# Reordering TensorE's and VectorE's work in the first slot of each batch of a cross-attention kernel

## The chip, the core and the metric

The kernel runs on one core of one Trainium2 chip. The metric is the time of one execution in device microseconds. TensorE (PE in the profile, with its weight loads as PEld), VectorE (DVE), ScalarE (ACT), GpSimd (POOL) and SyncE (SP, which issues the DMAs) run their own instruction streams and meet only at semaphores.

## What is computed

```python
x_q = einsum('oc,bcn->bno', w_qk, y)            # 32 batches, C = 256 channels, N = 1024 points
x_k = einsum('oc,bcn->bon', w_qk, x)
x_v = einsum('oc,bcn->bon', w_v, x) + b_v
energy = einsum('bnc,bcm->bnm', x_q, x_k)       # 1024 x 1024 for each batch
attention = softmax(energy, axis=-1)
attention = attention / (1e-07 + attention.sum(axis=1, keepdims=True))
x_r = einsum('bcn,bnm->bcm', x_v, attention)
x_r = relu(einsum('oc,bcn->bon', w_t, x - x_r) + b_t)
return x + x_r
```

All in fp32. Each number is split into a high and a low part (`_hi`, `_lo`), and every product is three matmuls (high x high, high x low, low x high), each 128 x 128 by 128 x 512.

## The kernel before

The program is software-pipelined by hand over the 32 batches. The order on each engine is the order in which its code is written, and every dependence is a semaphore wait written out.

For a batch, the 1024 energy rows are eight tiles of 128 rows, taken two at a time in four **slots** (t = 0 to 3; r = 0, 1 are the two tiles of a slot). The two tiles are one 2 x 2 block product, done in the seven-product way of Strassen's scheme: functions `p1` to `p7`, three matmuls each, into the four banks of `row_a` and `row_b` (`bank_a`, `bank_e` and `bank_c`, `bank_b`). In a slot ScalarE copies intermediate sums out to `ev` between the products: `copy_b` three times (S1 after p1, U2 after p6, U3 after p7, since p6 and p7 go on adding to the same bank) and `copy_e` once (after p5, before p3 adds to the same bank). p6 waits for the copy of S1, p7 for that of U2, p3 for `copy_e`. `row_a_done` says that tile 0 of the slot is complete, `row_b_done` (at p4) that tile 1 is.

Then, for each tile, VectorE adds the parts and takes the row's extremum (`energy_out`, L427, writing `p_sb` and `neg_max`), ScalarE takes the exponential (`exponent`, L296), VectorE takes the reciprocal of the row's sum (`row_inverse`, L435) and adds the scaled row to the column sums (`column_sum`, L442 and L445), ScalarE writes the scaled row's high part (`p_high`, L304) and VectorE its low part (`p_low`, L452). In the slot after, TensorE adds z x p into `pv` (`pv_pass`, L693), three passes for each of the two tiles; pass n covers both channel halves mt = 0, 1 of `pv`.

The end of a batch lies in the first slot of the next one (`first_pair`, for batches 1 to 31; batch 0 has `very_first_pair`). There TensorE adds W x to `pv` in four quarters of six matmuls each (`w_half`, L669: k = 0, 1 for the channel half mt = 0, k = 2, 3 for mt = 1, `w_done` at the second of each half), and VectorE's `finish(b - 1, mt)` (L496) takes the result of one channel half out of `pv` into `res`, with the relu and the addition of x. `finish` signals `out_ready`. Three things wait for it: SyncE's store of `res`, the load of the next x that stands behind that store in SyncE's queue, and the first `pv_pass` of the new batch, in the second slot, which overwrites `pv`: its first matmul waits for `finish` of mt = 0, its third for that of mt = 1.

Before the change the first slot of a batch runs on TensorE as p1, W0, p6, p5, W1, p7, p3, p2 (`row_a_done`), p4, W2, W3, and on VectorE as finish 0, energy_out of tile 0 and 1, row_inverse 0, column_sum 0, finish 1, row_inverse 1, column_sum 1, p_low 0, p_low 1. The second slot begins on TensorE with p1, p5, p2, p6 and the first `pv_pass`; on ScalarE with the copy of S1, which stands behind the first slot's exponentials and the first p_high.

Of the kernel before, what the change touches and what calls it, by code (L numbers as in the profile page):

```python
# [35 lines left out]
def xattn_kernel(nc: bass.Bass, x: bass.AP, y: bass.AP, w_qk: bass.AP, w_v: bass.AP, b_v: bass.AP,  # L36
                 w_t_T: bass.AP, b_t: bass.AP, out: bass.AP):
    B, C, N = x.shape
    KT = C // P
    NT = N // P  # L40
    NP = NT // 2
    NH = N // BANK
# [9 lines left out]
    with ctx:  # L52
# [3 lines left out]
        def sem(name):  # L56
            return ctx.enter_context(nc.semaphore(name))
# [53 lines left out]
        b_done, e_done, row_a_done, row_b_done = sem("b_done"), sem("e_done"), sem("row_a_done"), sem("row_b_done")  # L111
# [260 lines left out]
        def _(dve):  # L372
            setup_steps = [0]

            def setup(ins):

                setup_steps[0] += 1
                ins.then_inc(setup_dve, 1)
                dve.wait_ge(setup_dve, setup_steps[0])
# [28 lines left out]
            def z_low(b, h):  # L408
                dve.wait_ge(z_hi_done, 2 * b + h + 1)
                rows = slice(h * NP, (h + 1) * NP)  # L410
                src = (row_b, row_a)[h][:, :] if b > 0 else pv[:, h, :]
                nc.vector.tensor_tensor(z_lo[:, rows, :], src.rearrange("p (t o) -> p t o", t=NP),
                                        z_hi[:, rows, :].bitcast(FP32), ALU.subtract).then_inc(z_lo_done, 1)

            def energy_out(b, t, r):
                j = 2 * t + r
                if r == 0:
                    dve.wait_ge(row_a_done, NP * b + t + 1)
                    dve.wait_ge(b_copied, 3 * (NP * b + t) + 2)
                else:  # L420
                    dve.wait_ge(row_b_done, NP * b + t + 1)
                    dve.wait_ge(b_copied, 3 * (NP * b + t) + 3)
                    dve.wait_ge(e_copied, NP * b + t + 1)
                if b > 0 or t > 0:
                    dve.wait_ge(acc_done, NT * b + j - 1)
                    dve.wait_ge(p_lo_done, NT * b + j - 1)
                nc.vector.tensor_tensor_reduce(out=p_sb[r][:, :], in0=(row_a, row_b)[r][:, :],  # L427
                                               in1=ev[:, 2 * r:2 * r + 2, :].rearrange("p k n -> p (k n)"),
                                               scale=1.0, scalar=BIG, op0=ALU.add, op1=ALU.min,
                                               accum_out=neg_max[:, j:j + 1]).then_inc(max_done, 1)  # L430

            def row_inverse(b, t, r):
                j = 2 * t + r
                dve.wait_ge(exp_done, NT * b + j + 1)
                nc.vector.reciprocal(row_inv[:, j:j + 1], row_sum[:, j:j + 1]).then_inc(inv_done, 1)  # L435

            def column_sum(b, t, r):
                j = 2 * t + r
                inv = row_inv[:, j:j + 1]
                dve.wait_ge(inv_done, NT * b + j + 1)  # L440
                if j == 0:
                    nc.vector.tensor_scalar(colsum[:, :], p_sb[r][:, :], inv, None, ALU.mult).then_inc(acc_done, 1)  # L442
                else:
                    dve.wait_ge(acc_done, NT * b + j)
                    nc.vector.scalar_tensor_tensor(out=colsum[:, :], in0=p_sb[r][:, :], scalar=inv,  # L445
                                                   in1=colsum[:, :], op0=ALU.mult,
                                                   op1=ALU.add).then_inc(acc_done, 1)

            def p_low(b, t, r):
                j = 2 * t + r  # L450
                dve.wait_ge(p_hi_done, NT * b + j + 1)
                nc.vector.scalar_tensor_tensor(out=p_lo[r][:, :], in0=p_sb[r][:, :], scalar=row_inv[:, j:j + 1],  # L452
                                               in1=p_hi[r][:, :].bitcast(FP32), op0=ALU.mult,
                                               op1=ALU.subtract).then_inc(p_lo_done, 1)
# [4 lines left out]
            def turn(b):  # L459
                dve.wait_ge(acc_done, NT * (b + 1))  # L460
                nc.vector.transpose(turn_buf[:, :].rearrange("p (t q) -> p t q", q=Q),
                                    colsum[:, :].rearrange("p (t q) -> p t q", q=Q)).then_inc(turned, 1)
                dve.wait_ge(turned, b + 1)
                nc.vector.tensor_reduce(s_part[:, 0, :], turn_buf[:, :].rearrange("p (t q) -> p t q", q=Q), AX.X,  # L464
                                        ALU.add).then_inc(s_parted, 1)
                dve.wait_ge(s_parted, b + 1)
                for q in range(1, P // Q):
                    move(s_part[0:Q, q, :], s_part[q * Q:(q + 1) * Q, 0, :]).then_inc(s_gathered, 1)
# [22 lines left out]
            def finish(b, mt):  # L491
                dve.wait_ge(w_done, KT * b + mt + 1)
                dve.wait_ge(x_biased, KT * b + mt + 1)
                if b > 0:
                    dve.wait_ge(out_stored[mt], DMA * b)
                nc.vector.scalar_tensor_tensor(out=res[:, mt, :], in0=pv[:, mt, :], scalar=neg_bias[:, mt:mt + 1],  # L496
                                               in1=x_sb[b % 2][:, mt, :], op0=ALU.max,
                                               op1=ALU.add).then_inc(out_ready, 1)
# [15 lines left out]
                                               op0=ALU.max, op1=ALU.add).then_inc(out_ready, 1)  # L514

            def pair(b, t):
                if t == 0 and b > 0:
                    finish(b - 1, 0)
                energy_out(b, t, 0)
                energy_out(b, t, 1)  # L520
                if t == 0 and b == 0:
                    z_low(0, 0)
                if t == 1 and b == 0:
                    setup(nc.vector.tensor_copy(wtT_hi[:, :, :], wtT_sb))
                    setup(nc.vector.tensor_tensor(wtT_lo[:, :, :], wtT_sb, wtT_hi[:, :, :].bitcast(FP32),
                                                  ALU.subtract))
                row_inverse(b, t, 0)
                column_sum(b, t, 0)
                if t == 0 and b == 0:
                    z_low(0, 1)  # L530
                if t == 0 and b > 0:
                    finish(b - 1, 1)
                row_inverse(b, t, 1)
                column_sum(b, t, 1)
                if b == B - 1 and t == NP - 1:
                    turn(b)
                p_low(b, t, 0)
                p_low(b, t, 1)
# [53 lines left out]
        def _(pe):  # L592
# [6 lines left out]
            def product(dst, t, ya, gb, start):  # L599
                for n, (a, g) in enumerate(((y_hi, gx_hi), (y_hi, gx_lo), (y_lo, gx_hi))):  # L600
                    last = nc.tensor.matmul(dst, a[:, ya, rows_of(t)], g[:, gb, :], start=start and n == 0,  # L601
                                            stop=n == 2, skip_group_check=not start)
                return last
# [11 lines left out]
            def p6(b, t):  # L615
                if t == 0:
                    pe.wait_ge(t_lo_done, 2 * b + 1)
                pe.wait_ge(b_copied, 3 * (NP * b + t) + 1)
                product(bank_b, t, Y_S2, B_T2N, False).then_inc(b_done, 1)
# [14 lines left out]
            def p3(b, t):  # L634
                if t == 0:
                    pe.wait_ge(gx_lo_done, 3 * b + 3)
                pe.wait_ge(e_copied, NP * b + t + 1)
                return product(bank_e, t, Y_S4, B_N22, False)

            def p2(b, t):  # L640
                return product(bank_a, t, Y_A12, B_N21, True)

            def p4(b, t):
                product(bank_c, t, Y_A22, B_T4, True).then_inc(row_b_done, 1)
# [29 lines left out]
            def w_half(b, par, k):  # L674
                mt, h = k // NH, k % NH
                if h == 0:
                    pe.wait_ge(scaled, KT * b + mt + 1)
                last = w_block(par, mt, h)
                if h == NH - 1:
                    last.then_inc(w_done, 1)  # L680
# [30 lines left out]
            def first_pair(b, par):  # L711
                p1(b, 0)
                w_half(b - 1, 1 - par, 0)
                p6(b, 0)
                p5(b, 0)
                w_half(b - 1, 1 - par, 1)
                p7(b, 0)
                p3(b, 0)
                p2(b, 0).then_inc(row_a_done, 1)
                p4(b, 0)  # L720
                w_half(b - 1, 1 - par, 2)
                w_half(b - 1, 1 - par, 3)

            def next_pair(b, t, first=False):
                p1(b, t)
# [102 lines left out]
```

## Time and profile before

| | us |
|---|---|
| median of three runs | 1870.97 |
| the three runs | 1871.37, 1868.31, 1870.97 |
| the profiled execution, time | 1869.64 |
| the profiled execution, span from first to last instruction | 1867.7 |
| TensorE busy in it | 1859.1 |
| VectorE busy | 1506.9 |
| ScalarE busy | 1300.3 |
| GpSimd busy | 780.5 |

The time is the span and the 1.9 us around it. The granted TensorE clock is 0.999 of 2.4 GHz over the span. Matmuls overlap in the pipeline: one of 512 columns has a record of 0.39 us, while the next one starts much sooner, so what a group of them costs is read from the distances between starts.

### The profile page before, as it was taken

The page shows a single profiled execution, that of the slowest core. Times are in us where ns is not written, and L with a number is a line of the kernel's source. Part 1 is how long each engine was busy: PE and PEld are TensorE (multiplying, and loading weights), DVE is VectorE, ACT ScalarE, POOL GpSimd, SP SyncE. Part 2 cuts the span into 40 slices and gives each one's busy share as a digit, 9 for nine tenths or more (in the row PEclk, how much of TensorE's full clock was granted, in tenths as well). Part 3 has the DMA queues.
Part 4 walks back from the last instruction along what each step waited for, and adds up shares of the span by engine and source line. Part 5 has one row for each costly group of instructions (what it writes and reads, how often), then busy time and mean ns, then how long its engine had stood idle before and what let it go on. Part 6 is the DMA issues. An engine that isn't in the chain of part 4 may idle for free.

```text
span 1867.7 us, 26374 instructions
## 1 busy us (share of the span) xinstructions
PE 1859.1 (100%) x8884; PEld 1562.4 (84%) x8884; DVE 1506.9 (81%) x2036; ACT 1300.3 (70%) x1793; POOL 780.5 (42%) x415
## 2 busy tenths in 40 slices
PE   9999999999999999999999999999999999999999
PEld 7888888888888888888888888888888888888887
DVE  6888787887877878878778788787787877877878
ACT  6677766677666776667766677766677666776664
POOL 4542444533444334444244452444533444424430
PEclk9999999999999999999999999999999999999999
DMA  3111111011120111111111111111011111111100
GB/s 107 46 46 46 68 67 64 26 45 68 67 68 25 61 49 67 68 45 45 45 67 68 53 37 45 67 68 67 23 54 59 68 67 35 55 45 68 68 12 34
DMA packets 33947, 101.92 MB, mean 55 GB/s; under 512 B 4209, under 2 KB 4977, under 8 KB 33905
## 3 DMA queue, kind: packets, MB, share of 16 engines
q1 hardware_dynamic: 33360, 101.46, 15.7%
q8 instruction: 13, 0.21, 0.0%
q14 instruction: 30, 0.24, 0.0%
q10 hardware_dynamic: 544, 0.00, 0.0%
HBM read 67.90 MB, written 33.55 MB: 54 GB/s over the span
## 4 chain that ended last, share of the span: by engine, by line
PE 96%; DVE 2%; ACT 1%; issue 0%; DMA 0%; SPq 0%; DVEq 0%
PE pv L693 36%; PE row_b L601 19%; PE row_a L601 14%; PE pv L669 9%; PE row_a L661 5%; PE row_b L661 5%; PE row_a L652 4%; PE row_b L652 4%; DVE colsum L445 0%; DMA x_sb<-x 0%; DVE p_sb L427 0%; DVE p_lo L452 0%; PE pv L661 0%; DVE gx_lo L387 0%; DVE s_part L464 0%
## 5 line engine op out<-in xcount | busy, mean ns | idle before, releaser
L201 POOL TENSOR_TENSOR y_lo<-y_raw,y_hi 128x896 fp32r<-128x896 f32 x128 | 279.1, 2202 | 567.5 <-ACT y_hi L258 378.4
L452 DVE SCALAR_TENSOR_TENSOR p_lo<-p_sb,row_inv,p_hi 128x1024 fp32r<-128x1024 f32 x256 | 329.4, 1288 | 96.7 <-ACT p_hi L304 96.7
L287 ACT ACTIVATE ev<-row_b 128x512 f32<-128x512 f32 x384 | 228.5, 595 | 195.1 <-PE row_b L601 195.1
L186 POOL TENSOR_TENSOR x_lo<-x_sb,x_hi 128x1024 fp32r<-128x1024 f32 x63 | 152.5, 2422 | 447.1 <-ACT x_hi L246 447.1
L296 ACT ACTIVATE p_sb<-p_sb,neg_max 128x1024 f32<-128x1024 f32 x256 | 295.1, 1154 | 46.8 <-DVE neg_max L427 42.7
L304 ACT ACTIVATE p_hi<-p_sb,row_inv 128x1024 fp32r<-128x1024 f32 x256 | 292.4, 1142 | 32.8 <-PE pv L693 30.7
L445 DVE SCALAR_TENSOR_TENSOR colsum<-p_sb,row_inv,colsum 128x1024 f32<-128x1024 f32 x224 | 289.6, 1293 | 8.5 <-DVE row_inv L435 0.6
L693 PE MATMUL pv<-p_lo,z_hi 128*128 128x512 f32 x1024 | 273.9, 389 | 0.5 <-DVE p_lo L452 0.5
L693 PE MATMUL pv<-p_hi,z_hi 128*128 128x512 f32 x1024 | 273.9, 389 | 0.0
L693 PE MATMUL pv<-p_hi,z_lo 128*128 128x512 f32 x1024 | 273.7, 389 | 0.0
L693 PEld LDWEIGHTS pv<-p_lo,z_hi 128*128 128x128 f32 x1024 | 192.0, 188 | 41.1 <-DVE p_lo L452 1.3
L693 PEld LDWEIGHTS pv<-p_hi,z_hi 128*128 128x128 f32 x1024 | 192.2, 188 | 40.2
L693 PEld LDWEIGHTS pv<-p_hi,z_lo 128*128 128x128 f32 x1024 | 192.2, 188 | 39.9
L427 DVE CUSTOM_DVE_ANT_0 p_sb<-row_a,ev 128x1024 f32<-128x1024 f32 x128 | 156.5, 1223 | 70.0 <-PE row_a L601 65.0
L601 PE MATMUL row_b<-gx_hi,y_hi 128*128 128x512 f32 x512 | 203.2, 397 | 3.6 <-ACT ev L287 1.8
L601 PE MATMUL row_b<-gx_lo,y_hi 128*128 128x512 f32 x512 | 199.8, 390 | 0.0
L601 PE MATMUL row_b<-gx_hi,y_lo 128*128 128x512 f32 x512 | 199.6, 390 | 0.0
L427 DVE CUSTOM_DVE_ANT_0 p_sb<-row_b,ev 128x1024 f32<-128x1024 f32 x128 | 156.5, 1223 | 10.9 <-PE row_b L601 10.8
L211 POOL TENSOR_TENSOR gx_lo<-ev,gx_hi 128x1024 fp32r<-128x1024 f32 x63 | 150.4, 2409 | 1.3 <-ACT gx_hi L276 1.3
L601 PE MATMUL row_a<-gx_hi,y_hi 128*128 128x512 f32 x384 | 150.1, 391 | 0.0
L601 PE MATMUL row_a<-gx_lo,y_hi 128*128 128x512 f32 x384 | 149.9, 390 | 0.0
L601 PE MATMUL row_a<-gx_hi,y_lo 128*128 128x512 f32 x384 | 149.8, 390 | 0.0
(128 smaller groups left out, 3592.5 us busy)
## 6 DMA issues: line engine op xcount, KB each, us to landing
x_sb<-x SPq DMA_DIRECT2D x64, 512.0 KB, 4.1
out<-res SPq DMA_DIRECT2D x62, 512.0 KB, 2.9
y_raw<-y SPq DMA_DIRECT2D x64, 256.0 KB, 3.6
y_raw<-y SPq DMA_DIRECT2D x32, 512.0 KB, 3.7
out<-res SPq DMA_DIRECT2D x4, 256.0 KB, 2.0
res<-w_qk SPq DMA_DIRECT2D x1, 256.0 KB, 3.6
res<-w_t_T SPq DMA_DIRECT2D x1, 256.0 KB, 7.3
res<-w_v SPq DMA_DIRECT2D x1, 256.0 KB, 7.4
```

The lines of the kernel that those rows point to most:

```text
L186: nc.gpsimd.tensor_tensor(x_lo[par][:, kt, :], x_sb[par][:, kt, :], x_hi[par][:, kt, :].bitcast(FP32), ALU.subtract).then_inc(x_lo_done, 1)
L201: nc.gpsimd.tensor_tensor(y_lo[:, :, cols], y_raw[:, 1:8, cols], y_hi[:, :, cols].bitcast(FP32), ALU.subtract).then_inc(y_lo_done, 1)
L287: nc.scalar.activation(ev[:, to, :], bank_b, ACT.Copy, scale=scale).then_inc(b_copied, 1)
L296: nc.scalar.activation(p_sb[r][:, :], p_sb[r][:, :], ACT.Exp, scale=-1.0, bias=neg_max[:, j:j + 1], accum_out=row_sum[:, j:j + 1]).then_in ...
L304: nc.scalar.activation(p_hi[r][:, :], p_sb[r][:, :], ACT.Copy, scale=row_inv[:, j:j + 1]).then_inc(p_hi_done, 1)
L427: nc.vector.tensor_tensor_reduce(out=p_sb[r][:, :], in0=(row_a, row_b)[r][:, :], in1=ev[:, 2 * r:2 * r + 2, :].rearrange("p k n -> p (k n) ...
L445: nc.vector.scalar_tensor_tensor(out=colsum[:, :], in0=p_sb[r][:, :], scalar=inv, in1=colsum[:, :], op0=ALU.mult, op1=ALU.add).then_inc(ac ...
L452: nc.vector.scalar_tensor_tensor(out=p_lo[r][:, :], in0=p_sb[r][:, :], scalar=row_inv[:, j:j + 1], in1=p_hi[r][:, :].bitcast(FP32), op0=AL ...
L601: last = nc.tensor.matmul(dst, a[:, ya, rows_of(t)], g[:, gb, :], start=start and n == 0, stop=n == 2, skip_group_check=not start)
L661: last = nc.tensor.matmul(dst[:, i * C:(i + 1) * C], v[par][:, kt, rows_of(h * NP + i)], w[:, kt, :], start=(kt == 0 and n == 0), stop=(kt ...
L669: last = nc.tensor.matmul(pv[:, mt, cols_of(h)], w[:, kt, rows_of(mt)], v[par][:, kt, cols_of(h)], start=False, stop=(kt == KT - 1 and n = ...
L693: last = nc.tensor.matmul(pv[:, mt, cols_of(h)], z[:, j, rows_of(mt)], p[r][:, cols_of(h)], start=(t + r + n == 0), stop=(t == NP - 1 and ...
```

## The change

TensorE: in `first_pair` the second quarter of W x goes from between p5 and p7 to behind p4, so that one quarter (k = 0) stays among the products and three stand behind them; p2 moves into its place, and `row_a_done` is signalled by p3, which now completes `row_a`. VectorE: `finish(b - 1, 0)` goes from the front of the slot to behind the first column sum, and `finish(b - 1, 1)` from behind the first column sum to behind the second. No instruction is added or removed. The streams of ScalarE, GpSimd and SyncE are the same.

```diff
             def pair(b, t):
-                if t == 0 and b > 0:
-                    finish(b - 1, 0)
                 energy_out(b, t, 0)
                 energy_out(b, t, 1)
...
                 if t == 0 and b > 0:
-                    finish(b - 1, 1)
+                    finish(b - 1, 0)
                 row_inverse(b, t, 1)
                 column_sum(b, t, 1)
+                if t == 0 and b > 0:
+                    finish(b - 1, 1)
...
                 w_half(b - 1, 1 - par, 0)
                 p6(b, 0)
                 p5(b, 0)
-                w_half(b - 1, 1 - par, 1)
+                p2(b, 0)
                 p7(b, 0)
-                p3(b, 0)
-                p2(b, 0).then_inc(row_a_done, 1)
+                p3(b, 0).then_inc(row_a_done, 1)
                 p4(b, 0)
-                w_half(b - 1, 1 - par, 2)
-                w_half(b - 1, 1 - par, 3)
+                for k in range(1, KT * NH):
+                    w_half(b - 1, 1 - par, k)
```

On TensorE, the first slot of a batch from behind p5 on, before. L601 is a product's matmul, L669 one of a W quarter; the rows are W1, p7 (which waits for the copy of U2) and the first of p3 (which waits for `copy_e`):

```order
L669 MATMUL pv<-x_hi,wtT_hi 128x512
L669 MATMUL pv<-x_hi,wtT_lo 128x512
L669 MATMUL pv<-x_lo,wtT_hi 128x512
L669 MATMUL pv<-x_hi,wtT_hi 128x512
L669 MATMUL pv<-x_hi,wtT_lo 128x512
L669 MATMUL pv<-x_lo,wtT_hi 128x512
L601 MATMUL row_b<-gx_hi,y_hi 128x512 [waits b_copied,t_lo_done]
L601 MATMUL row_b<-gx_lo,y_hi 128x512
L601 MATMUL row_b<-gx_hi,y_lo 128x512
L601 MATMUL row_a<-gx_hi,y_hi 128x512 [waits e_copied,gx_lo_done]
```

The same place after the change, from behind p5 on: p2, p7, p3 and the first of p4.

```order
L601 MATMUL row_a<-gx_hi,y_hi 128x512
L601 MATMUL row_a<-gx_lo,y_hi 128x512
L601 MATMUL row_a<-gx_hi,y_lo 128x512
L601 MATMUL row_b<-gx_hi,y_hi 128x512 [waits b_copied,t_lo_done]
L601 MATMUL row_b<-gx_lo,y_hi 128x512
L601 MATMUL row_b<-gx_hi,y_lo 128x512
L601 MATMUL row_a<-gx_hi,y_hi 128x512 [waits e_copied,gx_lo_done]
L601 MATMUL row_a<-gx_lo,y_hi 128x512
L601 MATMUL row_a<-gx_hi,y_lo 128x512
L601 MATMUL row_b<-gx_hi,y_hi 128x512
```

p7, p3 and p4 each stand closer behind p5, and `row_a` is complete with the ninth matmul behind p5, where it was the fifteenth.

On VectorE, the first slot of a batch before, from the front (L427 with `row_a` is energy_out of tile 0, with `row_b` of tile 1; L496 is finish):

```order
L496 SCALAR_TENSOR_TENSOR res<-pv,neg_bias,x_sb 128x1024 [waits x_biased,w_done]
L427 ISA p_sb,neg_max<-row_a,ev 128x1024 [waits acc_done,p_lo_done,b_copied,row_a_done]
L427 ISA neg_max 128x1
L427 ISA p_sb,neg_max<-row_b,ev 128x1024 [waits acc_done,e_copied,p_lo_done,b_copied,row_b_done]
L427 ISA neg_max 128x1
L435 RECIPROCAL row_inv<-row_sum 128x1 [waits exp_done]
L442 TENSOR_SCALAR colsum<-p_sb,row_inv 128x1024 [waits inv_done]
L496 SCALAR_TENSOR_TENSOR res<-pv,neg_bias,x_sb 128x1024 [waits x_biased,w_done]
L435 RECIPROCAL row_inv<-row_sum 128x1 [waits exp_done]
L445 SCALAR_TENSOR_TENSOR colsum<-p_sb,row_inv,colsum 128x1024 [waits acc_done,inv_done]
L452 SCALAR_TENSOR_TENSOR p_lo<-p_sb,row_inv,p_hi 128x1024 [waits p_hi_done] x2
```

The same slot on VectorE after the change:

```order
L427 ISA p_sb,neg_max<-row_a,ev 128x1024 [waits acc_done,p_lo_done,b_copied,row_a_done]
L427 ISA neg_max 128x1
L427 ISA p_sb,neg_max<-row_b,ev 128x1024 [waits acc_done,e_copied,p_lo_done,b_copied,row_b_done]
L427 ISA neg_max 128x1
L435 RECIPROCAL row_inv<-row_sum 128x1 [waits exp_done]
L442 TENSOR_SCALAR colsum<-p_sb,row_inv 128x1024 [waits inv_done]
L496 SCALAR_TENSOR_TENSOR res<-pv,neg_bias,x_sb 128x1024 [waits x_biased,w_done]
L435 RECIPROCAL row_inv<-row_sum 128x1 [waits exp_done]
L445 SCALAR_TENSOR_TENSOR colsum<-p_sb,row_inv,colsum 128x1024 [waits acc_done,inv_done]
L496 SCALAR_TENSOR_TENSOR res<-pv,neg_bias,x_sb 128x1024 [waits x_biased,w_done]
L452 SCALAR_TENSOR_TENSOR p_lo<-p_sb,row_inv,p_hi 128x1024 [waits p_hi_done] x2
```

Each finish stands one stretch later: the first behind energy_out of both tiles and the first column sum, the second directly ahead of p_low.

## Rows read from the trace of the kernel before

**Rows 1.** The page, part 1: busy us (share of the span) and instructions.
```profile
PE 1859.1 (100%) x8884; PEld 1562.4 (84%) x8884; DVE 1506.9 (81%) x2036; ACT 1300.3 (70%) x1793; POOL 780.5 (42%) x415
```
**Rows 2.** The chain that ended last: start us, us, what; one batch's end.
```profile
933.97 5.44 PE pv L693 x24
939.40 2.87 PE row_b L661 x24
```
**Rows 3.** The waits: engine, line, releaser: us in total, times, longest us.
```profile
PEld row_b L601 <- ACT ev L287: 10.4, 33, 1.6
```
**Rows 4.** TensorE's timeline: start us, us, instruction; first slot and the next batch's.
```profile
945.00 0.40 PE L601 MATMUL row_b<-gx_hi,y_hi 128*128 128x512 f32 x1
...
951.64 0.39 PE L601 MATMUL row_a<-gx_hi,y_lo 128*128 128x512 f32 x1
...
957.08 0.39 PE L601 MATMUL row_a<-gx_hi,y_lo 128*128 128x512 f32 x1
957.31 0.49 PE L601 MATMUL row_b<-gx_hi,y_hi 128*128 128x512 f32 x1
957.64 0.39 PE L601 MATMUL row_b<-gx_lo,y_hi 128*128 128x512 f32 x1
...
1002.60 0.40 PE L601 MATMUL row_b<-gx_hi,y_hi 128*128 128x512 f32 x1
```
**Rows 5.** TensorE's weight loads at p6 of the second slot (idle before in brackets).
```profile
956.86 0.19 PEld L601 LDWEIGHTS row_a<-gx_hi,y_lo 128*128 128x128 f32 x1
957.30 0.19 PEld L601 LDWEIGHTS row_b<-gx_hi,y_hi 128*128 128x128 f32 x1 [0.25 <-ACT ev L287]
```
**Rows 6.** ScalarE's timeline of the same stretch.
```profile
947.95 0.60 ACT L287 ACTIVATE ev<-row_b 128x512 f32<-128x512 f32 x1 [1.24 <-PE row_b L601]
948.64 0.60 ACT L291 ACTIVATE ev<-row_a 128x512 f32<-128x512 f32 x1
950.71 0.60 ACT L287 ACTIVATE ev<-row_b 128x512 f32<-128x512 f32 x1 [1.47 <-PE row_b L601]
951.20 1.14 ACT L250 ACTIVATE x_sb<-x_sb,bias 128x1024 f32<-128x1024 f32 x1
953.34 1.16 ACT L296 ACTIVATE p_sb<-p_sb,neg_max 128x1024 f32<-128x1024 f32 x1 [0.99 <-DVE neg_max L427]
...
955.63 1.14 ACT L304 ACTIVATE p_hi<-p_sb,row_inv 128x1024 fp32r<-128x1024 f32 x1
956.67 0.57 ACT L287 ACTIVATE ev<-row_b 128x512 f32<-128x512 f32 x1
```
**Rows 7.** VectorE's timeline of the same stretch.
```profile
950.03 1.28 DVE L496 SCALAR_TENSOR_TENSOR res<-pv,neg_bias,x_sb 128x1024 f32<-128x1024 f32 x1 [2.55 <-PE pv L669]
952.07 1.22 DVE L427 CUSTOM_DVE_ANT_0 p_sb<-row_a,ev 128x1024 f32<-128x1024 f32 x1 [0.76 <-PE row_a L601]
...
954.61 0.17 DVE L435 RECIPROCAL row_inv<-row_sum 128x1 f32<-128x1 f32 x1 [0.17 <-ACT p_sb L296]
954.81 0.75 DVE L442 TENSOR_SCALAR colsum<-p_sb,row_inv 128x1024 f32<-128x1024 f32 x1
955.48 1.28 DVE L496 SCALAR_TENSOR_TENSOR res<-pv,neg_bias,x_sb 128x1024 f32<-128x1024 f32 x1
956.68 0.15 DVE L435 RECIPROCAL row_inv<-row_sum 128x1 f32<-128x1 f32 x1
956.87 1.29 DVE L445 SCALAR_TENSOR_TENSOR colsum<-p_sb,row_inv,colsum 128x1024 f32<-128x1024 f32 x1
958.07 1.28 DVE L452 SCALAR_TENSOR_TENSOR p_lo<-p_sb,row_inv,p_hi 128x1024 fp32r<-128x1024 f32 x1
```
**Rows 8.** SyncE's queue, ScalarE, page part 6: an x load, its first reader, its landing time.
```profile
951.94 0.38 SPq L144 DMA_DIRECT2D x_sb<-x  x1
...
968.98 1.05 ACT L246 ACTIVATE x_hi<-x_sb 128x1024 fp32r<-128x1024 f32 x1
...
x_sb<-x SPq DMA_DIRECT2D x64, 512.0 KB, 4.1
```

## The prediction

> **What bounds the kernel now.** The page's busy line is read first: TensorE is busy 1859.1 of 1867.7 us, VectorE 1506.9 [rows 1]. So the time is TensorE's stream, and an edit that removes no TensorE work can win only what that stream loses between matmuls. The busy line can't show that loss, because records overlap: a 512-column matmul is recorded with 0.39 us [rows 4], while 24 in an unbroken row take 5.44 us, 0.2267 us each, and 24 of 256 columns take 2.87 us, 0.1196 each [rows 2]. A middle batch has 228 of the first kind (84 in the products, 96 in pv, 24 in W x, 24 in the projection of x by g) and 48 of the second: 228 x 0.2267 + 48 x 0.1196 = 57.43 us. From the first matmul of one batch to that of the next it is 1002.60 - 945.00 = 57.60 us [rows 4]. TensorE loses 0.17 us a batch, no more; over the 31 batches that have this first slot that is 5.3 us, the ceiling of any gain.
>
> The timeline tells where. From matmul 0 (945.00) to matmul 29 of the batch (951.64) it should be 6.57 us and is 6.64: 0.07 go in small pieces at the front. From there to matmul 54 (957.31) 25 steps take 5.67 us, which is 25 x 0.2267: nothing is lost. Matmul 54 is the first of p6 in the second slot, and the next one starts 0.33 us later, not 0.227: 0.10 us lost [rows 4]. The weight load at that place names the cause: 0.25 us of idle time, ended by ScalarE's copy into ev [rows 5]. The waits list has that pair 33 times, 10.4 us [rows 3]; 31 of them fit the 31 batches. p6 waits for the copy of S1, which ran 956.67 to 957.24, straight behind p_high (955.63), the two exponentials (the first at 953.34) and, before these, energy_out of tile 0 on VectorE (952.07) [rows 6, 7]. That started on `row_a_done`, 0.43 us after the last p2 matmul started (951.64) [rows 4, 7]. So the lost 0.10 us hangs on the time at which `row_a` is complete.
>
> **The change part by part.** *TensorE.* Six W matmuls leave the stretch ahead of `row_a_done`: its last matmul is number 23 of the batch, not 29. 6 x 0.2267 = 1.36 us earlier: energy_out of tile 0 starts at 952.07 - 1.36 = 950.71. The number of matmuls is the same, so the moved quarter itself costs nothing.
>
> *The copies.* The cover between p5 and p3 falls from nine matmuls to six. With 0.07 lost at the front, matmul n starts at 945.07 + 0.2267 n. p7 is now matmul 18: 949.15. The copy of U2 ends at 947.95 + 0.60 = 948.55. p3 is number 21: 949.83; `copy_e` ends at 949.24 [rows 6]. How long ahead must a copy end? The one row with a loss says it: it ended at 957.24, p6 was due at 957.31 and in effect came 0.10 later, 0.17 behind the copy's end. So p7 could go at 948.72 and p3 at 949.41: 0.43 and 0.42 us to spare, cost nothing. Without that spare, each 0.1 us would cost 3.1 us over 31 batches.
>
> *ScalarE.* The copy of U3 starts 0.43 behind p7's last matmul (number 20, 949.60): 950.03. x_bias follows at the pace of rows 6 (0.49 later, 1.14 long) and ends at 951.66. The first exponential starts 1.27 behind energy_out [rows 6, 7]: 951.98, so x_bias is no hindrance by 0.32. The second is 1.15 later, p_high ends at 955.63 + 1.14 - 1.36 = 955.41. From there ScalarE is free and the copy of S1 waits only for its p1: last p1 matmul number 47, 955.72, + 0.43, copy of 0.60 until 956.75, + 0.17 = 956.92, and p6 is due at 957.31. **The 0.10 us go, with 0.39 to spare.**
>
> *VectorE.* The offsets from energy_out 0 are read off rows 7: row_inverse +2.54, column_sum +2.74, the next instruction +3.41, a finish takes 1.20 to the next start (955.48 to 956.68), column sum 1 starts 0.19 behind its reciprocal and hands on 1.20 later (956.87 to 958.07). From 950.71: column_sum 0 at 953.45, finish 0 at 954.12 (W1, number 32, is done at 952.32 + 0.39 = 952.71: ready), row_inverse 1 at 955.32, column sum 1 at 955.51, finish 1 at 956.71 (W3, number 44, done at 955.44: ready), ending 957.99, p_low 0 at 957.91. That was 958.07, so p_low is not later. VectorE's 0.76 us of idle time ahead of energy_out, and what stood ahead of that, are filled.
>
> *Who waits for the finishes.* finish 0 ends at 955.40 (before: 951.31) and finish 1 at 957.99 (before: 956.76) [rows 7]. The first pv_pass is due at number 57, 957.99, and its third matmul, which waits for finish 1, at number 59, 958.45. By the 0.17 above it could go at 958.16: **0.29 us to spare, the thinnest cover of the change.** The store of res and the x load behind it in SyncE's queue go some 4 us later for the first half: an x load was issued at 951.94, takes 4.1 us to land and is first read at 968.98 [rows 8]: 8 us remain. GpSimd has no instruction that waits for any of these.
>
> *Sum.* -0.10 us x 31 = -3.1 us. The 0.07 us at the front of the slot lie ahead of every moved instruction and stay; their bounds are 0 and 0.07 x 31 = 2.2 us, and I take 0, since matmuls 0 to 14 are the same. After that p6, pv_pass and all that follows come 0.10 earlier together, since every later wait is relative to TensorE's stream or ends early enough. Against the profiled execution: 1869.64 - 3.1 = 1866.5. That lies 1.3 us under the median of the three runs; against the median it is 1870.97 - 3.1 = 1867.9. I give **1867.6**, nearer to the median, as that is of more runs.
>
> *A page against the rows.* The Trainium skill, "Perfetto Trace Analysis", section Identifying the Most-Contended Engine, holds that TensorE's matmul busy share misjudges the headroom and that the busy share of the weight loads is one of the better measures. By the weight loads the wait is worth its 0.25 us of idle time [rows 5], an estimate of 7.8 us over 31 batches. The distances between matmul starts show only 0.10 us of it lost, since a weight load normally starts one matmul ahead; the busy share agrees with the page in so far as 100% says nothing of these 5 us.
>
> **The rivals.** *A, slower: finish 1 comes too late.* It now stands behind two energy rows, two column sums and finish 0 in one unbroken row on VectorE. If anything there or ahead of it runs more than 0.29 us longer than the rows say, TensorE waits at the third matmul of pv_pass, once a batch; the gain is used up at 0.39 us, and each 0.1 us beyond costs 3.1 us. The worst end is that energy_out 0 does not move at all: finish 1 then ends at 959.35, TensorE goes at 959.52 instead of 958.45, 1.07 us x 31 - 3.1 = +30 us, 1900. A middle case is 0.6 us late, 0.31 - 0.10 = 0.21 a batch: +6.5 us, 1876. Against it: every duration is of the same instruction in the same stretch, and no row shows VectorE slowed by its neighbours. *B, no gain: the cover of the copies fails.* The Trainium skill, same page, section Optimizing Tensor Performance, advises independent groups in rotating PSUM banks, so that a copy of one runs beside the matmuls of the next; the change takes an independent group out from between two uses of one bank. As a mechanism of this kernel: p3 must find `copy_e` done after six matmuls. If the copy came 0.5 us later than rows 6 have it, p3 would wait 0.1 and the gain would be eaten: 1869.6 by the profile, 1871.0 by the median. Against it stands the 0.42 us computed above. The case in which the change doesn't do what it says, because ScalarE copies S1 late for another reason, gives the same time. *C, more: the whole 0.17 us, or the weight loads' 0.25, come back.* That is 5.3 to 7.8 us: 1863.2 to 1865.7 by the median. Against it: the distances allow 0.17 at most.
>
> **How the numbers follow.** Forecast 0.78; A 0.08; B 0.08; C 0.06. The forecast is -0.17%, close to the 0.2% that a measurement of this kernel can tell from no change; the three runs spread over 3.06 us, 0.16%, so about 0.36 of its 0.78 falls beyond 0.2%. Faster: 0.28 + 0.06 = 0.34. Slower: A, and 0.02 of B: 0.10. Same: the rest, 0.56. The range reaches from the forecast less the spread of the runs (1867.6 - 3.0 = 1864.6), which takes in part of C, to B's 1871.0 and a little: 1871.2. What is left out is A, half of C and the edges.
>
> **What would show it.** Right: in the profile after, the second slot's first p6 matmul is followed after 0.227 us, the waits list no longer has the weight loads behind ScalarE's ev 31 times, energy_out 0 starts 1.36 us earlier in the batch (5.7 us behind its first matmul, before 7.07), and batches are 57.50 apart. Wrong by A: weight loads of pv waiting for VectorE's res about 31 times, at the third matmul of the first pv_pass. Wrong by B: weight loads of p7 or p3 in the first slot waiting for ev. Wrong by C: the front of the slot loses nothing, and batches are 57.43 apart. The forecast is wrong if the distance between batches does not fall by 0.10.

## The result, and the profile after

| | before | after |
|---|---|---|
| median of 18 runs each, us | 1870.12 | 1866.32 |
| lowest and highest | 1868.31 to 1871.37 | 1865.71 to 1866.80 |
| span of the profiled execution | 1867.7 | 1864.7 |

The changed kernel takes 0.998 of the time, 95% interval 0.9973 to 0.9986: 3.8 us less. The forecast was 1867.6 us: the prediction's sum is 3.1 us less, and 1867.6 lies 3.4 us under the median of the three runs that it had.

The page after, its head and its busy line, which answers to [rows 1]:

```profile
span 1864.7 us, 26374 instructions
...
PE 1856.5 (100%) x8884; PEld 1565.2 (84%) x8884; DVE 1503.8 (81%) x2036; ACT 1307.4 (70%) x1793; POOL 780.7 (42%) x415
```

TensorE is as full as before, with 2.6 us less. Two rows of the waits (engine, line, releaser: us in total, times, longest us); the second answers to [rows 3]:

```profile
DVE p_sb L427 <- PE row_a L601: 141.8, 93, 3.8
...
PEld row_b L601 <- ACT ev L287: 2.3, 2, 1.6
```

The weight loads that waited 33 times for ScalarE's ev do so twice, both in batch 0. VectorE now waits for `row_a` up to 3.8 us at a time: finish 0 no longer stands there. In the batch shown below it waits 3.21 us ahead of energy_out of tile 0, where it was 0.76 [rows 7].

TensorE's timeline of the same batch (it begins at 943.60 here, at 945.00 in [rows 4]):

```profile
943.60 0.40 PE L601 MATMUL row_b<-gx_hi,y_hi 128*128 128x512 f32 x1
...
948.86 0.39 PE L601 MATMUL row_a<-gx_hi,y_lo 128*128 128x512 f32 x1
...
955.89 0.39 PE L601 MATMUL row_b<-gx_hi,y_hi 128*128 128x512 f32 x1
956.12 0.39 PE L601 MATMUL row_b<-gx_lo,y_hi 128*128 128x512 f32 x1
956.34 0.39 PE L601 MATMUL row_b<-gx_hi,y_lo 128*128 128x512 f32 x1
956.57 1.07 PE L693 MATMUL pv<-p_hi,z_hi 128*128 128x512 f32 x4
957.48 0.39 PE L601 MATMUL row_a<-gx_hi,y_hi 128*128 128x512 f32 x1
...
1001.08 0.40 PE L601 MATMUL row_b<-gx_hi,y_hi 128*128 128x512 f32 x1
```

948.86 is the last matmul of p3, now number 23. 955.89 is the first of p6 in the second slot; the next starts 0.23 us later, where it was 0.33. The first pv_pass takes four steps, 0.91 us, without a pause. The next batch (last row) begins 57.48 us behind this one; it was 57.60.

ScalarE after, answering to [rows 6]:

```profile
946.55 0.60 ACT L287 ACTIVATE ev<-row_b 128x512 f32<-128x512 f32 x1 [1.24 <-PE row_b L601]
947.25 0.60 ACT L291 ACTIVATE ev<-row_a 128x512 f32<-128x512 f32 x1
948.61 0.60 ACT L287 ACTIVATE ev<-row_b 128x512 f32<-128x512 f32 x1 [0.76 <-PE row_b L601]
...
950.56 1.16 ACT L296 ACTIVATE p_sb<-p_sb,neg_max 128x1024 f32<-128x1024 f32 x1 [0.31 <-DVE neg_max L427]
...
952.85 1.14 ACT L304 ACTIVATE p_hi<-p_sb,row_inv 128x1024 fp32r<-128x1024 f32 x1
954.73 0.60 ACT L287 ACTIVATE ev<-row_b 128x512 f32<-128x512 f32 x1 [0.74 <-PE row_b L601]
```

The last row is the copy of S1. It waits 0.74 us for its own product instead of standing behind p_high, and ends at 955.33, 0.56 us ahead of p6.

VectorE after, answering to [rows 7]:

```profile
949.29 1.22 DVE L427 CUSTOM_DVE_ANT_0 p_sb<-row_a,ev 128x1024 f32<-128x1024 f32 x1 [3.21 <-PE row_a L601]
...
952.70 1.28 DVE L496 SCALAR_TENSOR_TENSOR res<-pv,neg_bias,x_sb 128x1024 f32<-128x1024 f32 x1
953.90 0.15 DVE L435 RECIPROCAL row_inv<-row_sum 128x1 f32<-128x1 f32 x1
954.08 1.29 DVE L445 SCALAR_TENSOR_TENSOR colsum<-p_sb,row_inv,colsum 128x1024 f32<-128x1024 f32 x1
955.29 1.28 DVE L496 SCALAR_TENSOR_TENSOR res<-pv,neg_bias,x_sb 128x1024 f32<-128x1024 f32 x1
956.48 1.28 DVE L452 SCALAR_TENSOR_TENSOR p_lo<-p_sb,row_inv,p_hi 128x1024 fp32r<-128x1024 f32 x1
```

energy_out of tile 0 starts 949.29 - 943.60 = 5.69 us behind the batch's first matmul, where it was 7.07. finish 1 ends at 955.29 + 1.28 = 956.57. The first matmul of pv_pass happens to start at 956.57 too, so the third, which needs finish 1, is due at 956.57 + 2 x 0.227 = 957.02.

### The profile page after: what moved, and what is told of

The parts are those of the page before. It is cut to its first block, busy times and chain, and to the rows that moved or that the text cites. A ratio compares the mean times of both kernels' runs of the same rounds, so it can differ in the third digit from the quotient of the medians.

```text
span 1864.7 us, 26374 instructions
## 1 busy us (share of the span) xinstructions
PE 1856.5 (100%) x8884; PEld 1565.2 (84%) x8884; DVE 1503.8 (81%) x2036; ACT 1307.4 (70%) x1793; POOL 780.7 (42%) x415
## 4 chain that ended last, share of the span: by engine, by line
PE 97%; DVE 2%; ACT 1%; issue 0%; DVEq 0%
PE pv L693 36%; PE row_b L601 19%; PE row_a L601 14%; PE pv L669 9%; PE row_a L661 5%; PE row_b L661 5%; PE row_a L652 4%; PE row_b L652 4%; DVE colsum L445 0%; DVE p_lo L452 0%; PE pv L766 0%; DVE p_sb L427 0%; PE pv L661 0%; DVE gx_lo L387 0%; PE pv L770 0%
## 5 line engine op out<-in xcount | busy, mean ns | idle before, releaser
L304 ACT ACTIVATE p_hi<-p_sb,row_inv 128x1024 fp32r<-128x1024 f32 x256 | 292.4, 1142 | 32.8 <-PE pv L693 30.7
L427 DVE CUSTOM_DVE_ANT_0 p_sb<-row_a,ev 128x1024 f32<-128x1024 f32 x128 | 156.5, 1223 | 146.7 <-PE row_a L601 141.8
L601 PE MATMUL row_b<-gx_hi,y_hi 128*128 128x512 f32 x512 | 200.1, 391 | 3.1 <-ACT ev L287 1.5
L601 PE MATMUL row_b<-gx_lo,y_hi 128*128 128x512 f32 x512 | 199.7, 390 | 0.0
L601 PE MATMUL row_b<-gx_hi,y_lo 128*128 128x512 f32 x512 | 199.6, 390 | 0.0
L427 DVE CUSTOM_DVE_ANT_0 p_sb<-row_b,ev 128x1024 f32<-128x1024 f32 x128 | 156.6, 1223 | 11.0 <-PE row_b L601 11.0
L601 PE MATMUL row_a<-gx_hi,y_hi 128*128 128x512 f32 x384 | 150.0, 391 | 0.0
L601 PE MATMUL row_a<-gx_hi,y_lo 128*128 128x512 f32 x384 | 150.0, 391 | 0.0
L601 PE MATMUL row_a<-gx_lo,y_hi 128*128 128x512 f32 x384 | 149.9, 390 | 0.0
```

Source lines behind the costliest of these rows:

```text
L304: nc.scalar.activation(p_hi[r][:, :], p_sb[r][:, :], ACT.Copy, scale=row_inv[:, j:j + 1]).then_inc(p_hi_done, 1)
```

## The experiments

The theory: the change is worth p6's wait for the copy of S1, about 0.1 us in each of 31 batches, and nothing else; VectorE's part is what lets TensorE's part work; and the thinnest cover is that of finish 1: it ends 0.45 us ahead of its matmul, and less the 0.17 us that the prediction allows behind a releaser 0.28 us are to spare. The rivals: one part alone brings the gain; the gain comes from fuller VectorE or from products that stand together; TensorE must have the release earlier than 0.17 us ahead. Each kernel was timed beside runs of the kernel before on the same chip, 1869.8 to 1870.4 us in median.

**The changed kernel again.**

> The changed kernel once more, beside the next three on the same chip: 1866.3 us, ratio 0.998.

1866.45 us, ratio 0.9979 [0.9970, 0.9988]: the result stands on another set of runs.

**TensorE's part alone.** Against the changed kernel:

```diff
             def pair(b, t):
+                if t == 0 and b > 0:
+                    finish(b - 1, 0)
                 energy_out(b, t, 0)
...
                 if t == 0 and b > 0:
-                    finish(b - 1, 0)
+                    finish(b - 1, 1)
                 row_inverse(b, t, 1)
                 column_sum(b, t, 1)
-                if t == 0 and b > 0:
-                    finish(b - 1, 1)
```

> TensorE's part of the change alone; VectorE keeps its old order, with finish 0 at the front of the slot. My theory: finish 0 now waits for W1, which is done at 952.71 on the clock of the profile before, so energy_out of tile 0 starts at 953.95, 1.88 us later than before instead of 1.36 earlier; TensorE stands still for that much more at the first p1 or p6 of the second slot, 31 times: about 58 us slower, 1928 us, ratio 1.031. The rival, that the earlier row_a_done alone brings the gain whatever VectorE's order, expects 1867 us, ratio 0.998.

1928.72 us, ratio 1.0315 [1.0299, 1.0331]. The waits of this kernel:

```profile
DVE res L496 <- PE pv L669: 163.4, 31, 5.8
...
PEld row_b L601 <- DVE neg_max L427: 38.2, 28, 1.4
...
PEld row_b L601 <- ACT ev L287: 29.4, 33, 1.6
```

VectorE stands at finish 0, with energy_out queued behind it, and TensorE waits for energy_out (neg_max) at p1 of the second slot and for the copy at p6. The rival falls.

**VectorE's part alone.** Against the changed kernel:

```diff
-                p2(b, 0)
+                w_half(b - 1, 1 - par, 1)
                 p7(b, 0)
-                p3(b, 0).then_inc(row_a_done, 1)
+                p3(b, 0)
+                p2(b, 0).then_inc(row_a_done, 1)
                 p4(b, 0)
-                for k in range(1, KT * NH):
-                    w_half(b - 1, 1 - par, k)
+                w_half(b - 1, 1 - par, 2)
+                w_half(b - 1, 1 - par, 3)
```

> VectorE's part alone; TensorE keeps its old order. My theory: energy_out of tile 0 stays 7.07 us behind the batch's first matmul, so the loss of 0.10 us at p6 stays, and finish 1 ends at 959.35 on the clock of the profile before, where the third matmul of the first pv_pass is due at 958.55: by the 0.17 us that TensorE needs behind a releaser it goes at 959.52, 0.97 us lost, 31 times: 30 us slower, 1900 us, ratio 1.016. The rival, that moving finish 0 from the front of VectorE's slot is what frees the time, expects 1867 us, ratio 0.998.

1900.54 us, ratio 1.0167 [1.0151, 1.0182]. A row of its waits:

```profile
PEld pv L693 <- DVE res L496: 34.5, 31, 1.1
```

This is rival A of the prediction, in its worst case: energy_out not earlier, finish 1 late at pv_pass in all 31 batches. Its price had been put at 30 us; it is 30.7. The rival, that moving finish 0 frees the time by itself, falls.

**A fill ahead of finish 1**, short (128x128) and long (128x512). Against the changed kernel, with a tile `pad` of that size:

```diff
                 if t == 0 and b > 0:
+                    nc.vector.memset(pad[:, :], 0.0)
                     finish(b - 1, 1)
```

> The changed kernel with one more VectorE instruction, a fill of 128x128 elements of an unused tile, between column sum 1 and finish 1, in each of the 31 slots. A fill of 128x256 took 0.27 us, so about 0.13 to 0.17 us. My theory: finish 1 has 0.28 us to spare (it ends 956.57 in the profile after, the third matmul of pv_pass is due at 957.02, and TensorE needs 0.17 behind a releaser), so the time is that of the changed kernel: 1866.3 us, ratio 0.998. The rival, that TensorE must have the release a whole weight load ahead (0.23 us before the matmul plus the delay of the signal, so about 0.1 to spare), expects 0.05 us x 31 = 1.5 us more: 1867.9, ratio 0.9988.

> The same with a fill of 128x512 elements, about 0.5 us (the estimate is twice the 0.27 us of 128x256). My theory: 0.5 - 0.28 = 0.22 us lost in each of 31 batches, 6.8 us: 1873.1 us, ratio 1.0016, with the weight load of the third pv_pass matmul waiting for VectorE's res 31 times. The rival with 0.1 us to spare expects 12 us: 1878.7, ratio 1.0046. If finish 1 did not matter at all: 1866.3, ratio 0.998.

Short: the fill takes 0.165 us in the profile; 1865.99 us, ratio 0.9979 [0.9970, 0.9988], beside 1866.45 for the changed kernel itself. But it overlaps its neighbours so far that finish 1 ends only 0.02 us later in the batch (13.00 us behind the first matmul, 12.98 without the fill, means of 30 batches), so this run decides nothing between the theory and the rival. Long: 1871.38 us, ratio 1.0008 [0.9999, 1.0017], 4.9 us more than the changed kernel. The waits of the long one, then VectorE's timeline in it:

```profile
PEld pv L695 <- DVE res L497: 8.8, 31, 0.3
```

```profile
955.97 1.29 DVE L446 SCALAR_TENSOR_TENSOR colsum<-p_sb,row_inv,colsum 128x1024 f32<-128x1024 f32 x1
957.32 0.48 DVE L535 MEMSET pad<- 128x512 f32 x1
957.72 1.16 DVE L497 SCALAR_TENSOR_TENSOR res<-pv,neg_bias,x_sb 128x1024 f32<-128x1024 f32 x1
```

Without the fill finish 1 would start 1.20 behind the column sum and end at 955.97 + 1.20 + 1.28 = 958.45; it ends at 958.88, 0.43 us later. With 0.28 us to spare that leaves 0.15 us lost a batch, 4.7 us over 31: measured 4.9. The expected 6.8 us came from 0.5 us for the fill, of which part overlaps its neighbours. The rival with 0.1 us to spare would have 0.33 x 31 = 10 us and falls. The 0.17 us are not the distance from a releaser's end to the next start: the third matmul of pv_pass starts 0.05 us behind the end of finish 1, and most of the loss, 0.11 us, lies in the step behind it. With that step counted in, 0.17 us is about right for VectorE's release as it was for ScalarE's.

**finish 1 one place earlier**, ahead of column sum 1, alone and with the long fill:

```diff
                 row_inverse(b, t, 1)
-                column_sum(b, t, 1)
                 if t == 0 and b > 0:
+                    nc.vector.memset(pad[:, :], 0.0)
                     finish(b - 1, 1)
+                column_sum(b, t, 1)
```

> The changed kernel with finish 1 one place earlier, between row_inverse 1 and column sum 1. It asks whether the last place that finish 1 was moved is worth anything. W3 is done 10.4 us behind the batch's first matmul, the reciprocal is over at 10.5, so finish 1 can start there and ends 1.2 us earlier, with 1.5 us to spare instead of 0.28. My theory: nothing waited for it before, so the time stays: 1866.4 us, ratio 0.998. The rival, that finish 1 must stand behind the column sums for the gain, expects p_low or the next slot to come later and up to 3 us more: 1869, ratio 0.9995.

> The same order with the long fill (128x512 elements, 0.48 us) ahead of finish 1. With finish 1 behind column sum 1 this fill cost 4.9 us. My theory: the fill cost time only through the end of finish 1; here finish 1 has 1.5 us to spare, so the time is 1866.4 us, ratio 0.998. The rival, that VectorE's own load in the slot is at its limit (p_low or the next slot's energy_out late), expects the 4.9 us again: 1871.3, ratio 1.0008.

Without the fill line 1866.15 us, ratio 0.9977 [0.9968, 0.9986]; with it 1866.13 us, ratio 0.9978 [0.9969, 0.9987]. The same fill that cost 4.9 us costs nothing 1.2 us earlier, though p_low 0 still starts 0.3 us later for it. So VectorE's load is not at a limit in the slot: what the fill cost came from the end of finish 1. And placing finish 1 behind the second column sum, and not ahead of it, brings nothing: it only makes the cover thin.

**The copy of S1 ahead of p_high, in the kernel before.** ScalarE alone is touched:

```diff
                 copy_b(b, t, 0, EV_S1, -1.0)
+                if t == 1 and not first:
+                    p_high(b, t - 1, 0, first)
                 if t == 0:
                     copy_b(b, t, 1, EV_U2, -1.0)
...
-                p_high(b, t, 0, first)
+                if t > 0 or first:
+                    p_high(b, t, 0, first)
```

> The kernel before, with neither part of the change; only on ScalarE the copy of S1 of the second slot goes ahead of the first slot's p_high of tile 0, for batches 1 to 31. My theory: what the change is worth is the wait of p6 for that copy and nothing else, so removing it in another place gives the same 0.10 to 0.11 us a batch: the copy ends at 956.75 on the clock of before, 0.39 us in time; p_high then ends at 957.78, 0.02 us in time for pv_pass, so the gain is 3.1 us, less anything that this thin cover costs: 1867.0 us, ratio 0.9983. The rival, that the gain comes from the idle time filled on VectorE or from the products standing together, expects 1870.1, ratio 1.000.

1867.20 us, ratio 0.9985 [0.9976, 0.9994]: 3.1 us less than before. Its ScalarE timeline:

```profile
953.43 0.60 ACT L287 ACTIVATE ev<-row_b 128x512 f32<-128x512 f32 x1 [0.42 <-PE row_b L604]
953.92 1.15 ACT L304 ACTIVATE p_hi<-p_sb,row_inv 128x1024 fp32r<-128x1024 f32 x1
```

The copy now goes first and p_high behind it. Neither `row_a_done` nor VectorE's finishes and p_low 0 have moved by more than 0.01 us in the batch, and most of the gain is there. So the wait of p6 is what the change removes, and it can be removed elsewhere. The time stays 0.75 us behind the changed kernel, with intervals that overlap; the batches of the two profiles are 57.53 and 57.49 us apart, which over 31 is about 1 us. p_high's thin cover is the likely cause. It ends at 953.92 + 1.15 = 955.07, and the weight load of the first pv_pass matmul, which needs it, starts 0.30 us behind the one before it, where 0.23 is normal:

```profile
954.59 0.19 PEld L604 LDWEIGHTS row_b<-gx_lo,y_hi 128*128 128x128 f32 x1
954.82 0.19 PEld L604 LDWEIGHTS row_b<-gx_hi,y_lo 128*128 128x128 f32 x1
955.12 0.81 PEld L696 LDWEIGHTS pv<-p_hi,z_hi 128*128 128x128 f32 x4
```

The matmul starts at 955.27, 0.20 us behind p_high's end, and the steps around it and just behind lose some 0.03 us a batch. If it is the cause, 0.17 us is no sharp limit: a release 0.20 us ahead costs a little here, one 0.45 us ahead (finish 1 in the changed kernel) nothing.

**GpSimd's sums of y later.** Against the changed kernel:

```diff
                 if not last:
+                    pool.wait_ge(max_done, NT * b + 1)
                     y_sums(b + 1)
```

> The changed kernel, with GpSimd's four sums of y (5.2 us, which run from 1.5 us ahead of the batch's first matmul to 3.7 us behind it) held back until energy_out of tile 0. What it asks is where the 0.05 to 0.07 us at the front of the slot come from. If GpSimd's sums slow TensorE's matmuls beside them, the front's matmuls go at 0.2267 us and the batch distance falls by about 0.05 us, 1.6 us in all: 1864.7 us against 1870.1 before, ratio 0.9971, unless the sums cost as much at their new place. If the loss belongs to TensorE's own change from 256 to 512 columns, or to ScalarE's and VectorE's work there, nothing changes: 1866.3, ratio 0.998. If the sums slow VectorE's two-input instructions by more than 0.29 us in the slot, finish 1 comes late: slower than 1866.3.

1928.03 us, ratio 1.0313 [1.0299, 1.0327]. The front of the slot on TensorE, matmuls 0 and 17 of a batch; then GpSimd's sums; then VectorE:

```profile
974.06 0.40 PE L602 MATMUL row_b<-gx_hi,y_hi 128*128 128x512 f32 x1
...
977.97 0.39 PE L602 MATMUL row_a<-gx_hi,y_lo 128*128 128x512 f32 x1
```

```profile
981.16 1.30 POOL L191 TENSOR_TENSOR y_raw<-y_raw 128x512 f32<-128x512 f32 x1 [8.56 <-DVE neg_max L428]
982.43 1.29 POOL L192 TENSOR_TENSOR y_raw<-y_raw 128x512 f32<-128x512 f32 x1
983.68 1.75 POOL L194 TENSOR_TENSOR y_raw<-y_raw 128x512 f32<-128x512 f32 x1
985.51 1.29 POOL L196 TENSOR_TENSOR y_raw<-y_raw 128x512 f32<-128x512 f32 x1
```

```profile
982.50 1.78 DVE L443 TENSOR_SCALAR colsum<-p_sb,row_inv 128x1024 f32<-128x1024 f32 x1
984.20 1.27 DVE L497 SCALAR_TENSOR_TENSOR res<-pv,neg_bias,x_sb 128x1024 f32<-128x1024 f32 x1
...
985.58 2.31 DVE L446 SCALAR_TENSOR_TENSOR colsum<-p_sb,row_inv,colsum 128x1024 f32<-128x1024 f32 x1
987.81 1.27 DVE L497 SCALAR_TENSOR_TENSOR res<-pv,neg_bias,x_sb 128x1024 f32<-128x1024 f32 x1
```

With GpSimd idle at the front (its first sum starts at 981.16), 17 steps still take 977.97 - 974.06 = 3.91 us instead of 17 x 0.2267 = 3.85. The small loss at the front is not GpSimd's; its cause stays open. But beside the sums the two column sums take 1.78 and 2.31 us instead of 0.75 and 1.29, while finish 0, one of whose inputs lies in PSUM, keeps its 1.27 beside the third sum. finish 1 ends 2.1 us late, TensorE waits for it (56.8 us at the weight loads of pv in the waits), and the kernel is as slow as with TensorE's part alone. So VectorE and GpSimd slowed each other here with no semaphore between them.

The Trainium skill, "SBUF — State Buffer", section Who interferes with whom, says that a VectorE instruction with two SBUF inputs contends with a GpSimd instruction that reads SBUF, that tensor_scalar, which has a form that uses both ports, can contend too, that one with a single SBUF input outside such forms does not, and that TensorE never waits on anyone. The trace agrees: the two column sums are of the two kinds that contend and grow, finish 0 is of the kind that does not, and TensorE's 25 steps beside the sums, from 981.14 to 986.81, take 0.227 us each.

## Why the prediction held, and where it was off

- **The ceiling and the place.** The time is TensorE's stream, and the recoverable loss sits between the first and second matmul of p6 in the second slot: shown. The distance there goes from 0.33 to 0.23 us, and removing that wait by another edit gives 3.1 of the 3.8 us.
- **The chain back to `row_a_done`.** energy_out was to come 1.36 us earlier; it comes 1.38 earlier. The spare times computed ahead were 0.39 us for the copy of S1, 0.43 for U2, 0.42 for `copy_e`, 0.29 for finish 1; the rows after give 0.39, 0.41, 0.39 and 0.28.
- **VectorE's row.** p_low 0 was to start 7.20 us behind energy_out; it starts 7.19 behind it, and 0.19 earlier in the batch than before (forecast 0.16). The x load was to go some 4 us later with 8 us left: after, the first one is issued at 954.60 and ScalarE reads it at 967.46:

```profile
954.60 0.38 SPq L144 DMA_DIRECT2D x_sb<-x  x1
...
967.46 1.05 ACT L246 ACTIVATE x_hi<-x_sb 128x1024 fp32r<-128x1024 f32 x1
```

- **The sum, -0.10 us x 31, was a little small.** From batch 1's first matmul to batch 31's the 30 batch distances add up to 1728.03 us before and 1724.77 after: 0.109 us each, 3.4 us over 31. Some 0.01 us stood behind the pause itself: the next matmuls ran a few ns slow, and I had counted only the step with the pause. The two profiles differ by only 3.0 us because the kernel's start, which the change does not touch, happened to take 0.75 us longer in the one after, while batch 0 came out 0.36 us shorter and the end 0.16 us shorter. What lies between 3.4 and the 3.8 us of the medians is not assigned; the ratio's interval reaches from 2.6 to 5.0 us.
- **The level of the forecast.** 1867.6 lies 1.3 us above the measured 1866.3, and 0.85 us of that is the starting point: the prediction leaned to the median of three runs, 1870.97, and that of 18 is 1870.12. Taken from the profiled execution, its own sum gave 1866.5. So how close the number came hung in part on the runs at hand; the chain of waits does not. The prediction also put the gain at the edge of what can be told from no change; with 18 runs of each the interval lies clear of no change.
- **The front of the slot** was put at no change, with a bound of 2.2 us: it stays.
- **Rival A** was real as a mechanism and not met: its worst case cost 30.7 us, and the loss with the long fill fits the 0.28 us of cover. The prediction's argument against it, that no row shows VectorE slowed by its neighbours, holds for the places that instructions have in those rows: with GpSimd's sums moved beside the column sums, finish 1 came 2.1 us late. **Rival B**: no copy came late. **C**: the weight loads' waits for ev fell from 10.4 to 2.3 us, 8.1 us, while the time fell by 3.8. So the distances between matmul starts gave the size here, not the idle time of the weight loads. The Trainium skill, "Perfetto Trace Analysis", section Identifying the Most-Contended Engine, judges TensorE's headroom by the busy share of the weight loads among others. That share is 84% before and after, while the stream lost 0.17 of 57.60 us a batch before, so by that share alone there would seem to be headroom that the distances do not show.

## What to carry to other kernels

On a full engine, price a wait by the extra distance between starts at that place, not by the waiting time that is listed for it. When an instruction is moved to let a signal come earlier, look at what stands ahead of the receiver in its own queue: here the halves alone cost 59 and 31 us and both together gained 3.8. Give a moved finish the earliest place at which its input is ready; one place later here left 0.28 us of cover for no gain.

## What was not expected

- GpSimd's four sums, moved beside VectorE's column sums, stretched these from 0.75 to 1.78 us and from 1.29 to 2.31 us, and cost 62 us, most of it through the late finish 1 (1.8 of 2.1 us a batch). Where the kernel has them they meet little VectorE work: 1.23 us in the 3.5 us from 945.0 of the profile before.
- A late release costs more than the pause that it shows: in the kernel with the long fill the matmul that waits starts 0.02 us late, the step behind it loses 0.11 us and the next few some 0.03 together. That adds up to the 0.16 us a batch that the time shows.
- Matmuls of 512 columns in unbroken rows keep 0.2267 us, but the first 17 of each batch, behind the 256-column ones, lose some 0.06 us in all, with or without GpSimd at work. No run here tells why.
